# A macaron Mamba block on eight cores: the step-size chain on GpSimd, with all call lists reordered

**Profile.** How to read it: one execution, slowest core, us unless ns; L and a number is a source line. 1 busy time by engine, 2 the same in 40 slices (tenths; PEclk the granted TensorE clock), 3 DMA queues, 4 the chain that set the end, 5 groups by cost and what they waited for, 6 DMA issues and landing times.

```text
span 100.8 us, 2188 instructions; the slowest of 8 cores (100.2 to 100.8 us)
## 1 busy us (share of the span) xinstructions
PE 95.2 (94%) x764; PEld 86.7 (86%) x764; DVE 77.3 (77%) x204; ACT 65.6 (65%) x129; POOL 40.4 (40%) x53
## 2 busy tenths in 40 slices
PE   5999989999999999999969999999999999999980
PEld 3768978999999999999946889799858999999980
DVE  0458995876685899999998999999998476955251
ACT  5225999996378998599994698675959002278300
POOL 7020405399239202999900465289007731000000
PEclk9999999999999999999999999999999999999999
DMA  2999998300000000000000000000000000030002
GB/s 35 217 239 333 323 274 264 131 0 0 0 3 10 0 0 0 0 0 7 0 0 0 0 3 7 0 0 3 0 0 7 0 0 0 7 104 0 0 27 77
DMA packets 2720, 5.21 MB, mean 52 GB/s; under 512 B 275, under 2 KB 1427, under 8 KB 2710
## 3 DMA queue, kind: packets, MB, share of 16 engines
q1 hardware_dynamic: 2710, 5.08, 17.5%
HBM read 4.56 MB, written 0.52 MB: 50 GB/s over the span
## 4 chain that ended last, share of the span: by engine, by line
PE 69%; ACT 9%; DVE 7%; DMA 7%; issue 4%; SPq 2%; DVEq 0%
PE bank L267 45%; PE bank L955 7%; DMA stage_ab<-in_wa 7%; PE bank L905 4%; PE bank L441 2%; PE bank L543 2%; PE bank L901 2%; DVE acc L628 2%; ACT hidf L511 2%; ACT L641 1%; PE bank L780 1%; ACT stage_ab L641 1%; ACT wb_hi L309 1%; DVE decay L805 1%; PE bank L795 1%
## 5 line engine op out<-in xcount | busy, mean ns | idle before, releaser
L267 PE MATMUL bank<-wb_hi,hid_hi 128*128 128x256 f32 x64 | 18.2, 284 | 0.0
L511 ACT ACTIVATE hidf<-bank,stage_ab 128x256 f32<-128x256 f32 x32 | 13.4, 473 | 7.3 <-PE bank L267 7.0
L267 PE MATMUL bank<-wb_lo,hid_hi 128*128 128x256 f32 x64 | 17.9, 280 | 0.0
L267 PE MATMUL bank<-wb_hi,hid_lo 128*128 128x256 f32 x64 | 17.9, 279 | 0.0
L628 DVE SCALAR_TENSOR_TENSOR acc<-bank,stage_ab,acc 128x255 f32<-128x255 f32 (+5 forms) x30 | 13.7, 472 | 2.2 <-ACT acc L612 1.8
L524 DVE TENSOR_TENSOR hid_lo<-hidf,hid_hi 128x512 fp32r<-128x512 f32 x14 | 10.1, 730 | 5.7 <-ACT hid_hi L518 5.7
L267 PE MATMUL bank<-xt_hi,wa_hi 128*128 128x256 f32 x64 | 13.0, 284 | 0.0
L267 PE MATMUL bank<-xt_lo,wa_hi 128*128 128x256 f32 x64 | 12.9, 283 | 0.0
L267 PE MATMUL bank<-xt_hi,wa_lo 128*128 128x256 f32 x64 | 12.7, 279 | 0.0
L267 PEld LDWEIGHTS bank<-wb_hi,hid_hi 128*128 128x128 f32 x64 | 12.0, 188 | 0.0
L267 PEld LDWEIGHTS bank<-wb_lo,hid_hi 128*128 128x128 f32 x64 | 12.0, 188 | 0.0
(11 more groups left out here) (132 smaller groups left out, 229.6 us busy)
## 6 DMA issues: line engine op xcount, KB each, us to landing
stage_ab<-in_wb SPq DMA_DIRECT2D x2, 512.0 KB, 7.9
stage_ab<-in_wa SPq DMA_DIRECT2D x3, 256.0 KB, 6.8
stage_io<-in_win SPq DMA_DIRECT2D x1, 640.0 KB, 10.3
X<-in_x SPq DMA_DIRECT2D x2, 256.0 KB, 4.6
stage_io<-in_win SPq DMA_DIRECT2D x2, 256.0 KB, 11.6
stage_io<-in_wout SPq DMA_DIRECT2D x1, 512.0 KB, 12.2
out<-X SPq DMA_DIRECT2D x4, 128.0 KB, 1.9
stage_ab<-in_wa SPq DMA_DIRECT2D x1, 284.5 KB, 3.2
```

The lines of the kernel that those rows point to most:

```text
L267: ins = pe.matmul(dst, lhs(a, k), rhs(b, k), start=begin and n == 0, stop=end and n == len(passes) - 1)
L511: ins = a.activation(hidf[n % 2][:, m, :], src[:, m * SEQ:(m + 1) * SEQ], func, bias=prm[:, Q_B0 + 2 * p + m:Q_B0 + 2 * p + m + 1])
```

**Timings so far.**

- time, median of 3 runs (lowest, highest): 102.78 us (102.64, 102.88)
- the profiled execution: its time, its span: 102.53 us, 100.8 us
- TensorE busy in the span: 95.2 us (94%)
- VectorE, ScalarE, GpSimd busy: 77.3, 65.6, 40.4 us
- granted TensorE clock, all 40 slices: 9 (90% or more of full speed)
- 50 to 52 us: TensorE, VectorE, GpSimd busy: 1.54, 2.00, 0.62 us
- 36 float32r matmuls in a row, from 35.75 us (chain that ended last): 4.24 us

**Reference program.**

```python
zxbcdt = jnp.einsum('bld,di->bli', hidden_states, W_in)   # gate | x, B, C | dt
...                                                       # conv over 4 taps, silu
dt = jax.nn.softplus(dt + dt_bias)
A = -jnp.exp(A_log)
dA = jnp.exp(dt * A)
def step(h, inp):
    x_t, B_t, C_t, dt_t, dA_t = inp
    h = h * dA_t[:, :, None, None] + (dt_t[:, :, None] * x_t)[..., None] * B_t[:, None, None, :]
    y = jnp.einsum('bhpn,bn->bhp', h, C_t)
    return (h, y)
...
y = y + D_skip * x; y = y * silu(gate)
y = y * rsqrt(mean(y * y) + EPS) * norm_w
return jnp.einsum('bld,do->blo', y, W_out)
```

**Modification.** ScalarE forms exp(+|r|). VectorE forms min(e, 1e38) + 0.5 and its reciprocal, which is twice the old ratio; the factors of two go into the series' coefficients. The fifteen steps from there on run on GpSimd, in its two-operand forms. All engines' lists and the order of PSUM banks are reordered.

```diff
+E_HIGH = 1e38
 PSUM_FILLS = [
...
-            a.activation(e, av, ACT.Exp, scale=-1.0).then_inc(dt["e"], 1)
+            a.activation(e, av, ACT.Exp).then_inc(dt["e"], 1)
-        SERIES = artanh_series(5)
-        DT_STEPS = 8 + len(SERIES)
-        def dve_dt_step(v, s, n):
...
+        SERIES = [c / 2 ** (2 * k + 1) for k, c in enumerate(artanh_series(5))]
+        SERIES_STEPS = 2 * len(SERIES) - 1
+        DT_STEPS = SERIES_STEPS + 6
+        def dve_dt_ratio(v, s, n):
+            e, ratio = row(s)[6:8]
+            if n == 0:
+                v.wait_ge(dt["e"], s + 1)
+                v.tensor_scalar(ratio, e, E_HIGH, 0.5, ALU.min, ALU.add).then_inc(dt["ratio"], 1)
+            else:
+                v.wait_ge(dt["ratio"], 2 * s + 1)
+                v.reciprocal(ratio, ratio).then_inc(dt["ratio"], 1)
+        def pool_dt_step(g, s, n):
+            r, a, p, r2, dtt, ratio = (row(s)[i] for i in (0, 1, 2, 3, 5, 7))
+            top = len(SERIES) - 1
+            if n:
+                g.wait_ge(dt["step"], s * DT_STEPS + n)
+            else:
+                g.wait_ge(dt["ratio"], 2 * s + 2)
+            if n == 0:
+                ins = g.tensor_tensor(r2, ratio, ratio, ALU.mult)
+            elif n == 1:
+                ins = g.tensor_scalar(p, r2, SERIES[top], SERIES[top - 1], ALU.mult, ALU.add)
+            elif n == SERIES_STEPS - 1:
+                ins = g.tensor_tensor(p, p, ratio, ALU.mult)
+            elif n < SERIES_STEPS and n % 2 == 0:
+                ins = g.tensor_tensor(p, p, r2, ALU.mult)
+            elif n < SERIES_STEPS:
+                ins = g.tensor_scalar(p, p, SERIES[top - 2 - (n - 3) // 2], None, ALU.add)
+            elif n == SERIES_STEPS:
+                ins = g.tensor_scalar(dtt, r, 0.0, None, ALU.max)
+            elif n == SERIES_STEPS + 1:
+                ins = g.tensor_tensor(dtt, dtt, p, ALU.add)
...
         def _(pe):
...
             pe_first(pe, 1, 2)
+            pe_second(pe, 1, 0, 0)
             pe_first(pe, 1, 3)
             pe_turn(pe, 2)
-            pe_second(pe, 1, 0, 0)
             pe_second(pe, 1, 1, 0)
+            pe_second(pe, 1, 1, 1)
             pe_bcdt(pe, 0)
+            pe_second(pe, 1, 0, 1)
+            pe_dt(pe, 0)
             pe_pair(pe, 0, 'X', 0)
-            pe_dt(pe, 0)
-            pe_second(pe, 1, 1, 1)
-            pe_second(pe, 1, 0, 1)
             pe_second(pe, 1, 1, 2)
             pe_second(pe, 1, 1, 3)
             pe_second(pe, 1, 0, 2)
             pe_second(pe, 1, 0, 3)
             pe_pair(pe, 0, 'X', 1)
+            pe_sums(pe, 0)
+            pe_decay(pe, 0, 0, 1)
+            pe_decay(pe, 0, 0, 0)
             pe_pair(pe, 0, 'G', 0)
+            pe_decay(pe, 0, 1, 0)
+            pe_decay(pe, 0, 1, 1)
             pe_bc(pe, 0)
-            pe_decay(pe, 0, 0, 1)
-            pe_sums(pe, 0)
-            pe_decay(pe, 0, 1, 0)
             pe_turn(pe, 3)
-            pe_decay(pe, 0, 1, 1)
...
         def _(g):
...
             hidden_lo(g, 1, 3)
+            pool_dt_step(g, 0, 0)
...
+            pool_dt_step(g, 0, 14)
             pool_wi_lo(g, 3)
+            pool_wi_lo(g, 4)
             pool_rstd(g, 3)
             pool_shift(g, 3)
...
             pool_skip(g, 0)
+            pool_dt_step(g, 1, 0)
             pool_squares(g, 0, 0)
+            pool_dt_step(g, 1, 1)
+            pool_dt_step(g, 1, 2)
             pool_squares(g, 0, 1)
...
+            pool_dt_step(g, 1, 14)
+            pool_rstd(g, 4)
             pool_scaled_bc(g, 1)
```

More of the change, by code:

```diff
@@ L250, in macaron @@
         ff = {e: sem(f"ffn_{e}") for e in ("dot", "masks", "hhi", "hlo", "hlo_pool")}
-        dt = {e: sem(f"dt_{e}") for e in ("rows", "av", "clip0", "clip1", "eA", "e", "step", "dA")}
+        dt = {e: sem(f"dt_{e}") for e in ("rows", "av", "clip0", "clip1", "eA", "e", "ratio", "step", "dA")}
         mx = {e: sem(f"mix_{e}") for e in (
@@ L708, in act_e @@
             a.wait_ge(dt["av"], s + 1)
-            a.activation(e, av, ACT.Exp, scale=-1.0).then_inc(dt["e"], 1)
-        SERIES = artanh_series(5)
-        DT_STEPS = 8 + len(SERIES)
-        def dve_dt_step(v, s, n):
-            r, a, p, r2, dtt, ratio, e = (row(s)[i] for i in (0, 1, 2, 3, 5, 7, 6))
+            a.activation(e, av, ACT.Exp).then_inc(dt["e"], 1)
+        SERIES = [c / 2 ** (2 * k + 1) for k, c in enumerate(artanh_series(5))]
+        SERIES_STEPS = 2 * len(SERIES) - 1
+        DT_STEPS = SERIES_STEPS + 6
@@ L718, in dve_dt_step @@
             if n:
-                v.wait_ge(dt["step"], s * DT_STEPS + n)
+                g.wait_ge(dt["step"], s * DT_STEPS + n)
             else:
-                v.wait_ge(dt["e"], s + 1)
-            top = len(SERIES) - 1
+                g.wait_ge(dt["ratio"], 2 * s + 2)
             if n == 0:
-                ins = v.tensor_scalar(ratio, e, 2.0, None, ALU.add)
+                ins = g.tensor_tensor(r2, ratio, ratio, ALU.mult)
             elif n == 1:
[L726 to L744, removed]
@@ new lines, in pool_dt_step @@
+                ins = g.tensor_scalar(p, r2, SERIES[top], SERIES[top - 1], ALU.mult, ALU.add)
[9 more added lines that the diff above has]
+                ins = g.tensor_tensor(dtt, dtt, p, ALU.add)
+            elif n == SERIES_STEPS + 2:
+                g.wait_ge(dt["eA"], 1)
+                ins = g.tensor_tensor(by_head(a), by_head(dtt), per_head(eA[:, 2 * NH:3 * NH]), ALU.mult)
+            elif n == SERIES_STEPS + 3:
+                ins = g.tensor_scalar(a, a, FAST, None, ALU.min)
+            elif n == SERIES_STEPS + 4:
+                ins = g.tensor_tensor(by_head(a), by_head(a), per_head(eA[:, 3 * NH:4 * NH]), ALU.mult)
@@ L745, in dve_dt_step @@
             else:
-                ins = v.tensor_scalar(a, a, FAST, None, ALU.min)
+                ins = g.tensor_scalar(a, a, FAST, None, ALU.min)
             ins.then_inc(dt["step"], 1)
@@ L1043, in _ @@
         def _(pe):
-            for n in range(0, 23):
+            for n in range(0, 22):
                 pe_warm(pe, n)
             pe_turn(pe, 0)
-            for n in range(23, 32):
+            for n in range(22, 32):
                 pe_warm(pe, n)
@@ L1052, in _ @@
             pe_turn(pe, 1)
+            pe_gate_rows(pe)
             pe_first(pe, 0, 3)
-            pe_gate_rows(pe)
-            pe_second(pe, 0, 1, 0)
+            pe_first(pe, 1, 1)
             pe_first(pe, 1, 0)
             pe_second(pe, 0, 0, 0)
+            pe_second(pe, 0, 0, 1)
+            pe_second(pe, 0, 1, 0)
             pe_second(pe, 0, 1, 1)
-            pe_second(pe, 0, 0, 1)
-            pe_first(pe, 1, 1)
             pe_second(pe, 0, 0, 2)
@@ L1089, in _ @@
             pe_pair(pe, 1, 'X', 0)
-            pe_dt(pe, 1)
+            pe_cpt(pe, 0)
             pe_px(pe, 0, 0)
             pe_px(pe, 0, 1)
-            pe_decay(pe, 0, 0, 0)
-            pe_cpt(pe, 0)
-            pe_pair(pe, 1, 'G', 0)
+            pe_dt(pe, 1)
             pe_pair(pe, 1, 'X', 1)
@@ L1099, in _ @@
             pe_y(pe, 0, 1)
+            pe_bc(pe, 1)
             pe_out(pe, 0, 0)
             pe_ms(pe, 0, 0)
-            pe_bc(pe, 1)
+            pe_pair(pe, 1, 'G', 1)
+            pe_ms(pe, 0, 1)
             pe_out(pe, 0, 1)
-            pe_ms(pe, 0, 1)
+            pe_pair(pe, 1, 'G', 0)
+            pe_px(pe, 1, 0)
+            pe_px(pe, 1, 1)
             pe_sums(pe, 1)
-            pe_pair(pe, 1, 'G', 1)
-            pe_decay(pe, 1, 1, 1)
-            pe_decay(pe, 1, 1, 0)
+            pe_turn(pe, 4)
             pe_decay(pe, 1, 0, 1)
             pe_decay(pe, 1, 0, 0)
-            pe_turn(pe, 4)
-            pe_px(pe, 1, 0)
-            pe_px(pe, 1, 1)
+            pe_decay(pe, 1, 1, 0)
+            pe_decay(pe, 1, 1, 1)
             pe_cpt(pe, 1)
+            pe_state(pe, 1)
+            pe_first(pe, 2, 1)
             pe_first(pe, 2, 0)
             pe_first(pe, 2, 2)
-            pe_first(pe, 2, 1)
+            pe_y(pe, 1, 0)
             pe_first(pe, 2, 3)
-            pe_state(pe, 1)
-            pe_y(pe, 1, 0)
             pe_y(pe, 1, 1)
             pe_out(pe, 1, 0)
+            pe_ms(pe, 1, 0)
             pe_out(pe, 1, 1)
-            pe_ms(pe, 1, 0)
+            pe_ms(pe, 1, 1)
             pe_second(pe, 2, 1, 0)
-            pe_ms(pe, 1, 1)
+            pe_second(pe, 2, 1, 2)
+            pe_second(pe, 2, 0, 0)
             pe_second(pe, 2, 1, 1)
-            pe_second(pe, 2, 1, 2)
+            pe_second(pe, 2, 0, 1)
             pe_second(pe, 2, 0, 2)
-            pe_second(pe, 2, 0, 0)
+            pe_turn(pe, 5)
             pe_second(pe, 2, 0, 3)
-            pe_turn(pe, 5)
-            pe_second(pe, 2, 0, 1)
             pe_second(pe, 2, 1, 3)
             pe_first(pe, 3, 0)
+            pe_first(pe, 3, 2)
             pe_first(pe, 3, 1)
-            pe_first(pe, 3, 2)
+            pe_first(pe, 3, 3)
             pe_second(pe, 3, 0, 0)
-            pe_first(pe, 3, 3)
             pe_second(pe, 3, 1, 0)
+            pe_second(pe, 3, 0, 1)
+            pe_second(pe, 3, 1, 2)
```

(230 more changed lines are left out.)

**Forecast.** The prediction took TensorE to bound the kernel: 0.9 and 0.2 us regained less 0.6 us lost, about 0.5 us faster, giving 102.3 us, range 101.3 to 104.0.

**Effect.** Slower: a run takes 1.0% more time than it did.

The changed kernel took 103.86 us (median of 4 runs, 103.64 to 103.98) beside 102.71 us for the kernel before (4 runs, 102.46 to 102.88): slower by 1.0%, ratio 1.010, 95% interval 1.0056 to 1.0143. The span of the profiled execution is 101.9 us in place of 100.8 us. VectorE's busy time fell from 77.3 to 75.1 us, GpSimd's rose from 40.4 to 46.6 us; the granted clock stayed at full speed.

What follows compares the result with a forecast made beforehand.

Steps and rivals of the forecast that it cites:

- VectorE's relief: Around 50 us, time taken from busy VectorE returns to TensorE, at most about 0.9 us from the state-product and first output-product waits.
- A link costs 0.3 us: GpSimd chain of fifteen operations, 0.3 us each: 4.5 us, ending near 38.9 us; TensorE asks for the sums near 38.4.
- The loss for the first sequence: At TensorE's request for the step-size sums near 38.4 us, a new stall of about 0.6 us, exponential behind it.
- The later transposes: TensorE's later transposes waiting for normalised rows regain no more than about 0.2 us from VectorE's relief.
- The way to slower: GpSimd links cost 0.4 us, chain ends 1.5 us later, queued work holds next projections; stall 2.1 us, 103.8 us; slower 0.37.

**Why the prediction was wrong.**

The main cause of the slowdown is the length of the step-size chain on GpSimd: fifteen dependent operations of 0.31 us each, which TensorE asks for before they are done, once for each of the two sequences. From the first step-size transposes to the last matmul, with equal work in both kernels, TensorE took 65.68 us before and 66.78 us after, 1.10 us more. Taking six of the fifteen links (1.9 us) out of both chains brought the stretch to 65.08 us, 1.70 us back and below the kernel before; out of the first chain alone it gave back 0.92 us, out of the second alone 0.84 us.

Nearly all of the net loss came with the second sequence. When the first sequence's output projection starts, the changed kernel is only about 0.1 us behind, an estimate; when the second's starts, with equally many matmuls done, it is 1.01 us behind.

I forecast 0.5 us faster, as 0.9 and 0.2 regained less 0.6 lost, and it became 1.15 us slower. Point by point:

- *VectorE's relief gives TensorE 0.9 us back around 50 us.* The amount came, but not by this way as far as the runs show. The waits of 0.5 and 0.4 us are gone, and TensorE is busy for all of the 15 us from 45 to 60 us, where it had been for 14.16. But with the chain alone moved to GpSimd, in the old lists, both waits stayed at 0.5 and 0.4 us. None of the steps that the change takes off VectorE lay around 50 us: in the kernel before, the first chain's last step and the second chain's first stand at

```profile
39.73 0.17 DVE L746 TENSOR_SCALAR dtv<-dtv 128x16 f32<-128x16 f32 x1
...
52.80 0.15 DVE L724 TENSOR_SCALAR dec<-dec 128x16 f32<-128x16 f32 x1
```

  and the two waits end at 51.9 and 52.7 us. What did change there is the order: VectorE takes up the second sequence's step sizes (L684) at 51.4 us, behind its work on the state, where it did so at 47.6 us ahead of it. So the runs point to the new lists, to which I gave no gain of their own; that the sum had 0.9 us there was luck.
- *A link costs 0.3 us, the first chain ends near 38.9 us, and TensorE asks for the running sums of the step sizes near 38.4.* The link was 0.31 us, the end 38.26 us, the request 38.07 us. The direct wait was 0.33 us, where I had 0.6.
- *The loss for the first sequence is this wait.* Too small: the first chain's six links gave back 0.92 us. TensorE also waited 0.20 us (to 41.96 us) and 0.14 us (to 43.46 us) for VectorE's scans of the decay matrices behind the sums, and with the first chain alone shortened all three waits were gone. ScalarE waited for the chain as well, 3.65 us, with a convolution's two starts and the silu of B and C queued behind the exponential; its timeline shows them late, past a table load (start us, us, instruction), but what they cost TensorE was not measured by itself:

```profile
38.29 0.31 ACT L768 ACTIVATE dec<-dtv,cst 128x16 f32<-128x16 f32 x1 [3.65 <-POOL dtv L757]
38.50 1.00 ACT L612 ACTIVATE acc<-bank,stage_ab 128x256 f32<-128x256 f32 x2
39.40 0.19 ACT L781 ACTIVATE dec<-bank 128x32 f32<-128x32 f32 x1
39.61 1.28 ACT L636 ACT_TABLE_LOAD   x1
40.90 0.42 ACT L636 ACTIVATE bt<-acc 16x256 f32<-16x256 f32 x1
```

- *The later transposes, of the fifth norm, regain 0.2 us, and nothing is lost for the second sequence.* This is the step that failed. I costed the chain once, where it runs alone, and left its second run out of the sum. There its links alternate with squares and roots, so that it takes 8.3 us, and the reciprocal root of the fifth norm stands behind its last link in GpSimd's list, 0.54 us after its input was there. TensorE waited 0.24 us for the sums and 0.55 us for the transposes, and their second half started late by another 0.26 us. Six links fewer here gave back 0.84 us.
- *The way to slower: links of 0.4 us and queued work, 103.8 us.* The time came out at 103.86 us, by another road: the links did not cost more, and the queued reciprocal root that TensorE met was the fifth norm's, behind the second chain. That the two figures agree is luck.

The Trainium skill, GPSIMD Engine Reference, section "Engine selection", sends elementwise work on a tile to VectorE rather than GpSimd. These runs agree at 128 x 16: a step of the old chain, put on VectorE in one piece, followed the last after 0.21 us, and a link on GpSimd after 0.31 us. The Trainium skill, ScalarE: Activation LUTs, section "What ACT_TABLE_LOAD costs", measures the load itself at about 1283 ns; the one above took 1.28 us.

What stays open: how much the reordering alone is worth with the chain on VectorE. Put there in one piece it took 109.33 us, with a TensorE wait of 3.2 us made by that placing, and no better placing was tried. Of the 1.10 us, visible idle time of TensorE makes up only some 0.4 us net. The rows show a 128x256 matmul for 0.28 us where the next starts after 0.12 us, so each wait hides about 0.16 us more under a modelled end, an estimate; how the rest divides among the waits was not separated.

**What to carry to other kernels.**

A chain of small dependent operations is priced by links times the spacing from start to start, once for every time it runs, and then by who waits for its end: here each 1.9 us of links cost TensorE 0.8 to 0.9 us. Before it moves to an idle engine, read that engine's whole list from the chain's first input to its last reader: here other work slipped between the links of the second chain, which took 8.3 us in place of 4.7, and a root that TensorE needed stood behind them. And before time is taken off a busy engine, look whether what is taken stands ahead of the wait that is to shrink. A change of lists is costed by asking, on the bounding engine, when each result is now asked for and when it is there.

**What the runs showed of the hardware.**

After TensorE had been idle for 3.2 us (the old chain in one piece on VectorE, wait up to 38.1 us) the granted clock, 0.75 on average from 36 to 38 us, was 0.50 from 38 to 42 us and 0.55 to 44 us; after 4.1 us (the GpSimd chain in the old lists) it was 0.50 from 66 to 72 us. At half the clock, 1.2 of 2.4 GHz, a 128x256 matmul followed the last after 0.21 us, where the same run has 0.12 us at the full one. Some 6 us at half the clock are an estimated 3 us of matmul time, so a wait and the slow clock behind it come to about 6 and 7 us of the 6.7 and 7.5 us that these two kernels took more than the kernel before; the rest was not traced. The waits of the changed kernel, at most 0.6 us in its middle, left the clock at full speed.
